# Two-layer attention and MoE kernel: the chosen tokens gathered with the picks as stationaries, and no idle products between the quads

### What does this kernel compute?

```python
logits = jnp.einsum('bsd,ed->bse', x, gate_w) + gate_b
probs = jax.nn.softmax(logits, axis=-2)
vals_t, idx_t = jax.lax.top_k(probs.transpose(0, 2, 1), K)      # K = 8 of 256 tokens
vals = vals_t.transpose(0, 2, 1)
idx = idx_t.transpose(0, 2, 1)
flat_idx = idx.reshape(b, K * E)
tok = jnp.take_along_axis(x, flat_idx[:, :, None], axis=1)
tok = tok.reshape(b, K, E, d)
merged = jnp.einsum('bked,bke->bed', tok, vals)                 # one row per batch and expert
h = jnp.einsum('bei,eih->beh', jnp.concatenate([merged, ones], -1), w1)
h = jax.nn.gelu(h, approximate=False)
o = jnp.einsum('bej,ejo->beo', jnp.concatenate([h, ones], -1), w2)
out_tok = jnp.einsum('beo,bke->bkeo', o, vals).reshape(b, K * E, d)
out = jnp.zeros_like(x).at[jnp.arange(b)[:, None], flat_idx].add(out_tok)
```

### What was edited?

The picks become the stationary (32 columns, one column group of the array per batch) and the rows are streamed, 128 columns each; the two row tiles are the outer loop. The sum stands in PSUM as batch and expert by features, in bank 5 (`psG`). ScalarE copies it to SBUF (`got`), behind the copy of `pickT` in its order, and TensorE turns it into `psM`, now in bank 6. The products of `keep_streaming` after quads 0 and 2 are gone; the one ahead of the stage stays.

```diff
+        got = ph.sb("got", [128, C])
...
-        psP, psM = bank[:, 4, 0:2 * 128], bank[:, 5, 0:4 * E0]
+        psP, psG, psM = bank[:, 4, 0:2 * 128], bank[:, 5, 0:C], bank[:, 6, 0:4 * E0]
...
                     act.wait_ge(s_psP, q + 1)
                     nc.scalar.copy(flat(pickT[:]), psP).then_inc(s_pickT, 1)
+                    act.wait_ge(s_psG, q + 1)
+                    nc.scalar.copy(got[:], psG).then_inc(s_got, 1)
...
                     if q:
                         pe.wait_ge(s_merged, q)
-                    for i in range(4):
-                        for t in range(2):
-                            last = mm(psM[:, E0 * i:E0 * i + E0], normal_rows(q)[:, 2 * i + t, :], pickT[:, t, 32 * i:32 * i + 32], t == 0, t == 1)
-                    last.then_inc(s_psM, 1)
+                    for t in range(2):
+                        for i in range(4):
+                            last = mm(psG[E0 * i:E0 * i + E0, :], pickT[:, t, 32 * i:32 * i + 32], normal_rows(q)[:, 2 * i + t, :], t == 0, t == 1)
+                    last.then_inc(s_psG, 1)
+                    pe.wait_ge(s_got, q + 1)
+                    nc.tensor.transpose(psM, got[:], ident[:]).then_inc(s_psM, 1)
...
                     gathered(q)
-                    if q in (0, 2):
-                        keep_streaming(1)
```

More of the change, by code:

```diff
@@ L1402, in phase_ffn0 @@
             "rstats", "rmv", "rvar", "rrstd", "rshift", "xr", "psX", "turned"))
+        s_psG, s_got = S("psG"), S("got")
         wprod, w_ready, vo_ready = S("wprod"), S("w_ready"), S("vo_ready")
```

### Where does the old version spend its time?

The page is one execution under the profiler, slowest core; times in us unless marked ns, Lnnn a source line. Parts: engine busy times, 40 slices in busy tenths (PEclk is TensorE's granted clock), DMA queues, the critical chain, the costliest instruction groups (busy, mean ns, idle before and its releaser), DMA issues. The chain is left out here.

```text
span 1604.3 us, 51164 instructions
## 1 busy us (share of the span) xinstructions
PE 1508.7 (94%) x18764; PEld 961.2 (60%) x18764; DVE 1163.8 (73%) x5053; ACT 1013.1 (63%) x3690; POOL 750.7 (47%) x949
## 2 busy tenths in 40 slices
PE   6789999999999999999999999786899997899997
PEld 4346566656666666666656665554677775566664
DVE  6567888888788887788787877536478774666665
ACT  2267787787778778778778778324677773233331
POOL 3545556556556555655655654105457672101001
PEclk9789999999999999999999999777699999999998
DMA  5442232233233233233223224562000000000000
GB/s 180 125 99 65 71 75 68 62 74 75 61 73 78 62 73 77 64 74 78 64 66 75 73 57 128 203 230 77 1 3 2 2 2 1 7 8 8 14 8 14
DMA packets 77930, 103.22 MB, mean 64 GB/s; under 512 B 27081, under 2 KB 35826, under 8 KB 77170
## 3 DMA queue, kind: packets, MB, share of 16 engines
q1 hardware_dynamic: 77298, 99.42, 23.0%
q10 hardware_dynamic: 384, 0.52, 0.1%
HBM read 34.34 MB, written 6.82 MB: 26 GB/s over the span
## 5 line engine op out<-in xcount | busy, mean ns | idle before, releaser
L1125 ACT ACTIVATE at_p<-at_p,at_nm 128x256 f32<-128x256 f32 (+7 forms) x1024 | 414.0, 406 | 148.4 <-DVE at_nm L1011 141.4
L866 POOL TENSOR_TENSOR at_p<-at_p,at_rz 128x512 f32<-128x512 f32 (+4 forms) x384 | 330.9, 862 | 305.0 <-DVE at_rz L1018 304.8
L1011 DVE CUSTOM_DVE_ANT_0 at_p<-at_psS,at_e_mask 128x256 f32<-128x256 f32 (+7 forms) x1024 | 262.1, 302 | 124.7 <-PE at_psS L1158 121.6
L1158 PE MATMUL at_psS<-at_kk,at_qT 128*32 128x512 f32 (+7 forms) x4096 | 314.3, 411 | 1.1 <-issue 1.1
L1257 PEld LDWEIGHTS at_psT<-main_ident,at_p 128*128 128x128 f32 x1536 | 168.1, 140 | 69.8 <-issue 36.0
L1257 PE MATMUL at_psT<-main_ident,at_p 128*128 128x128 f32 x1536 | 205.8, 277 | 1.8 <-POOL at_p L866 1.6
L886 POOL TENSOR_TENSOR main_spare<-at_rc,at_rsn 128x512 f32<-128x512 f32 x128 | 163.7, 1279 | 81.6 <-DVE at_rsn L931 81.6
L1125 ACT ACTIVATION_READ_ACCUMULATOR at_p<-at_p,at_nm 128x1 f32 x1024 | 192.8, 188 | 0.0
L2379 ACT ACTIVATE moe_s<-moe_ps,moe_e_b 128x512 f32<-128x512 f32 x80 | 55.0, 687 | 164.9 <-PE moe_ps L2539 164.9
L2539 PE MATMUL moe_ps<-main_xT_all,moe_e_w 128*128 128x512 f32 x320 | 152.1, 607 | 0.0
L1158 PEld LDWEIGHTS at_psS<-at_kk,at_qT 128*32 128x32 f32 x4096 | 106.7, 110 | 72.4 <-issue 47.7
(11 more groups left out here) (337 smaller groups left out, 2906.5 us busy)
## 6 DMA issues: line engine op xcount, KB each, us to landing
at_qT<-main_spare SPq DMA_DIRECT2D x504, 64.0 KB, 2.0
at_kk<-main_spare SPq DMA_DIRECT2D x384, 64.0 KB, 2.0
ffn_w<-w SPq DMA_DIRECT2D x10, 1024.0 KB, 12.8
main_spare<-w SPq DMA_DIRECT2D x6, 1024.0 KB, 6.7
ks_dram<-l_pT SPq DMA_DIRECT2D x12, 256.0 KB, 4.2
at_ksb<-ks_dram SPq DMA_DIRECT2D x16, 192.0 KB, 2.7
main_resid<-x SPq DMA_DIRECT2D x8, 256.0 KB, 5.7
main_at_qk<-w_bias SPq DMA_DIRECT2D x1, 2048.0 KB, 14.9
```

Of the source, the lines that this page charges most:

```text
L866: nc.gpsimd.tensor_tensor(pv, pv, rz[:, r, 0:n_].unsqueeze(2).to_broadcast([128, n_, w]), ALU.mult).then_inc(norm_ready, 1)
L1011: nc.vector.tensor_tensor_reduce(p[:, s % P_RING, of_p], psS[:, s % 2, of_bank], mask[:, 256 - w:256], -1.0, FLT_MAX, ALU.add, ALU.min, nm ...
L1125: last = nc.scalar.activation(seg, seg, ACT.Exp, bias=nm[:, r, i:i + 1], scale=-1.0, accum_out=z[:, r, i:i + 1])
L1158: return nc.tensor.matmul(out, lhsT, rhs, start=start, stop=stop, skip_group_check=True)
```

### What were the times without the change?

| what | value |
|---|---|
| median of three runs | 1597.64 us (1593.35 to 1598.65) |
| the profiled execution, and its span | 1606.06 us, 1604.3 us |
| TensorE busy (share of the span) | 1508.7 us (94%) |
| VectorE, ScalarE, GpSimd busy | 73%, 63%, 47% |
| from the first gather's start to the last merge's end | 1034.76 to 1058.63 us of the span |

### Faster or slower?

The kernel needs nearly the same time, 0.27% less.

The changed kernel takes 1594.94 us (median of 20 runs, 1590.30 to 1599.07) against 1598.83 us for the kernel before (median of 20, 1593.35 to 1604.60). The ratio is 0.9973, with a 95% interval of 0.9961 to 0.9984, so between 2.6 and 6.2 us are gained, with 4.3 us in the middle.

What follows compares the result with a forecast made beforehand. The prediction took TensorE to set the stage's pace and the softmax to become the limit; its chain moved the last merge from 1058.63 to about 1053.9 us, 4.7 us gained, giving 1593.0 us, between 1588.5 and 1598.0 us.

Steps and rivals of the forecast that it cites:

- TensorE sets the pace in the stage, and the experts wait for the last merge: First gather to last merge: TensorE is the limit, and the experts' products can't start before the last merge at 1058.63 us.
- A gather takes 1.1 us, as the gate's products in the same column groups do: Each quad's gather: eight products of 128 columns in four column groups, 1.1 us for 3.63, sized from the gate's 1.08 us.
- A copy of 0.4 and a turn of 0.45 us come behind it: Behind each gather: a copy as for the merge and one turn, making 1.95 us with the gather.
- Only half of the shorter products counts, as the copy of the sums holds up the next quad's exponential: ScalarE's order: exponential starts at about 1036.3, not 1034.60 us; picks 1 ready at 1038.9, not 1037.2; softmax becomes the limit.
- The stretch gets 4.7 us shorter: First gather to last merge: the last merge comes at about 1053.9 us against 1058.63, a gain of 4.7 us.
- the turned rows of quad 3: In the chain, behind the first gather's sums copied and turned at 1042.1 us: quad 3's rows are turned at 1044.1 us.
- The turn of picks 2, the scores, gather 2 and its copy: Chain piece behind quad 3's turned rows, from 1044.1 to 1047.5 us, given 3.40 us.
- The exponential and picks 3: Chain piece behind gather 2 and its copy, from 1047.5 to 1050.2 us, given 2.70 us.
- from picks 3 to the last merge: End of the chain: turn and copy 1.2, gather 1.1, copy 0.4, turn 0.5, merge 0.4, to about 1053.9 us.
- The unread products don't buy the clock: Two unread products of 2.06 us: the clock is at half until about 1063 us, through both of them.
- Steady streaming is needed, else the experts' steps run at 1.2 GHz and the time is 1611 us: Experts' steps, strongest rival: their products take twice as long, about 18 us more; the chance given for slower was 0.10.
- The weights' loads follow the shift: Experts' weights, loading ahead of the last merge: they should follow its earlier end; no size given.

### Why was the prediction right?

The forecast was 1593.0 us from 1597.64, 4.7 us gained, by a chain through the stage of the four quads (four batches each), with a range of 1588.5 to 1598.0 us. The stage is counted from the first gather's start to the last merge's end. The kernels measured beside each other gave 1594.94 against 1598.83 us, ratio 0.9973 (2.6 to 6.2 us gained). The likeliest single outcome named, at 0.46, was faster by over 0.3%; 0.27% was measured, with an interval of 0.16 to 0.39%.

The main cause is the turned-round gather, in which the 32 columns of the picks are loaded and the 128 columns of the rows are streamed: it takes 1.08 us in place of 3.63 (0.61 us for the third of the four, at the higher clock). With it alone, and the unread products left in, the kernel took 1593.98 us against 1600.13 (ratio 0.9965, interval 0.9950 to 0.9980), all of the gain. With the unread products alone taken out and the old gather kept, it took 1599.38 us against 1600.13 (ratio 1.0000, interval 0.9981 to 1.0019), though the stretch from the first gather to the last merge was 3.25 us shorter in its trace. Its executions had a median granted clock of 0.9585, against 0.962 in the kernel before, so the times neither confirm nor exclude a gain of about 2 us (an estimate). The two halves don't add up: with the new gather, the stretch was 17.45 us with the unread products left in and 17.89 us without them.

- *TensorE sets the pace in the stage, and the experts wait for the last merge.* Right. In the kernel before, the picks of the second quad (picks 1, counted from 0) were ready 1.15 us before the gather ahead of them ended. The experts' first product followed the last merge by less than 0.1 us, before and after.
- *A gather takes 1.1 us, as the gate's products in the same column groups do.* Right: 1.08 us in place of 3.63, since the loads of its stationaries fell from 3.49 to 0.62 us.
- *A copy of 0.4 and a turn of 0.45 us come behind it.* The copy of the sums was sized too high: it took 0.27 us, where the merge, of the same 128x128 values but with a strided destination, took 0.38; whether the stride makes the difference wasn't tried. The turn took 0.47 us. The gather, copy and turn took 1.93 us against the 1.95 of the sum, since two gaps of 0.06 and 0.05 us between them, which it left out, made up for the copy.
- *Only half of the shorter products counts, as the copy of the sums holds up the next quad's exponential.* Right as a mechanism. After the change TensorE waited 2.05 us for picks 1 and 2.57 us for picks 3. With the exponential put ahead of that copy, the stretch from first gather to last merge fell from 17.89 to 16.14 us. TensorE then still waited 0.59 and 1.55 us for these picks, so the softmax stayed the limit. Four gathers at 1.95 in place of 3.63 us and two unread products of 2.06 us make 10.8 us; the stretch got 5.98 us shorter.
- *The stretch gets 4.7 us shorter.* Sized too low: it fell from 23.87 to 17.89 us, by 5.98. Counted from the first gather's start, picks 1 were given 4.14 us and took 3.93, and the turned rows of quad 3 were given 9.34 and took 8.86. The largest miss is the piece behind them. The turn of picks 2, the scores, gather 2 and its copy were given 3.40 us and took 2.58 (1037.61 to 1040.19 us). The clock stood at 2.4 GHz from about 1039.1 us, so that the gather took 0.61 us; with the unread products left in, where this piece ran at 1.2 GHz, it took 2.94 us. So about 0.36 of the 0.82 us is the clock, which is luck, and 0.46 a piece sized too long. The exponential and picks 3 were given 2.70 us and took 2.89, and from picks 3 to the last merge 3.70 us were given and 3.56 taken.
- *The unread products don't buy the clock.* Right for the rise, as far as one execution of each kernel shows. Behind the experts' first product it rose after 5.0 us before the change and after 4.5 us with the new gather and the unread products kept; without them it rose after 2.7 us in the changed kernel, 3.3 us with the old gather, and 4.3 us with the exponential moved. These five are estimates from the mean clock over a microsecond.
- *Steady streaming is needed, else the experts' steps run at 1.2 GHz and the time is 1611 us.* This rival didn't happen: the granted clock was 1.00 from 1050 us on through the experts' steps of the changed kernel. Its price had no row beside it, but has the right size: from there to the end of the steps TensorE was busy for 19.30 us, which twice as long would have lengthened by about as much (an estimate).
- *The weights' loads follow the shift.* Held in the changed kernel: from the last merge to the end of the eight steps it took 31.16 us, against 31.77 before.

That the forecast of the time is nearer than that of the stage is partly luck. Of the 5.98 us, counted from the stage's opening product, 5.94 are there at the last merge, 6.55 after the experts' steps (the clock rose sooner), and 5.1 at the first scores of the next attention. Of the 1.4 us lost between the last two, 0.58 are in one of GpSimd's small operations, which took longer once, in the changed kernel's timeline:

```profile
1101.84 1.59 POOL L1509 TENSOR_TENSOR ffn_rstd_y<-ffn_var_y,ffn_halfneg 128x4 f32<-128x4 f32 x1
```

The same operation took 1.01 us in the kernel before (at 1114.67). One execution can't say that this comes of the change, and the rest of the 1.4 us isn't assigned. From the last merge to the end, the code is the same in all five kernels, and the profiled executions took 545.67 us (before), 546.66 (changed), 543.01 (unread products kept), 541.78 (old gather without them) and 548.40 (exponential ahead). That spread of 6.6 us is larger than the whole effect, so the last microsecond isn't assigned.

### What carries over to other kernels?

When one operand of a small product has 32 columns and the other 128, see what the array loads and what it streams: with the narrow one as the stationary, the loads fell from 3.49 to 0.62 us and four column groups ran together, which paid for a further copy and turn (0.27 and 0.47 us). When the engine that set the pace gets faster, look at once for what stands in the other engines' order: here a copy that serves the fast engine stood ahead of the exponential that feeds the next round, and it held back 1.75 us of the stage. An idle-time filler cost time in the stage only while its engine set the pace: the same two products cost 3.25 us of the stage with the old gather and nothing with the new one. When the executions of one kernel lie 12 us apart, look at their mean granted clock before trusting a difference of 1 or 2 us.

### What did the runs show of the hardware that was not expected?

A busy TensorE didn't bring its clock up in the kernel before. The granted clock stayed at 0.50 from 1023 to 1063 us, while the engine was busy 3.9 to 5.0 us of every 5 from 1025.5 us on. In the changed kernel the clock rose within the stage, at about 1039.1 us, with the engine busy 4.34 us of the 5 before and 2.10 us of the 5 before those. One such window of each kernel, before and after:

```profile
1035.50:1040.50 5.00, 5.00 (x18) 3.64 (x17) 4.44 (x15) 0.38 (x1) 0.00 (x0) 0.50 1.03 386
...
1034.00:1039.00 5.00, 4.34 (x35) 2.71 (x35) 3.44 (x13) 2.69 (x7) 0.00 (x0) 0.50 1.05 384
```

Just before the rise the engine had turned eight tiles and two picks and was streaming the scores' 256 columns in column groups. The same work stood in the kernel before, from 1044.58 us, between two old gathers, and the clock didn't rise there. With the exponential moved it rose within the stage too, at about 1037.3 us; with the old gather and no unread products it did not. But it also rose at about 1024.3 us, before the first gather, with the unread products kept, where the code up to there is that of the changed kernel. So what brings the rise isn't shown, and the rise within the stage is no sure part of the gain.

The time of an execution goes with its mean granted clock: among 24 executions of the kernel before, the one at 0.973 took 1591.05 us and the two at 0.958 took 1602.13 and 1603.27 us.
